# Attention scores as float32 products of four 32-row blocks instead of six stacked bfloat16 parts, with the two halves of a tile in different steps

## The chip, the cores and the metric

The kernel runs on one core of one Trainium2 chip. The metric is device microseconds (us) of one execution. A core has engines that run their own instruction queues in order and wait for each other by semaphores: TensorE (PE, matrix products; its weight loads are shown apart as PEld), VectorE (DVE), ScalarE (ACT), GpSimd (POOL) and SyncE (SP, which issues transfers). TensorE's results land in eight PSUM banks.

## The reference

A "macaron" block over x of shape (8, 512, 128): half a mixture-of-experts feed-forward, attention, and the feed-forward again.

```python
x = x + 0.5 * ffn(layernorm(x))          # top-1 router, 16 experts, gelu, 128 -> 512 -> 128
x = x + attn(layernorm(x))
x = x + 0.5 * ffn(layernorm(x))
# attn: 8 query heads of 16, 4 key/value heads, rotary embedding, per-head directional bias
scores = jnp.einsum('bhtd,bhsd->bhts', q, k) * SCALE + head_scales * (qp[..., :, None] * kp[..., None, :])
allowed = (j <= i) & ((j < SINKS) | (j >= i - WINDOW + 1))   # window of 128, 4 sink tokens
attn = softmax(where(allowed, scores, -inf)); out = (attn @ v) @ Wo
```

## The kernel before

Everything is float32 outside the scores. The program has four parts in time: routing of the tokens to slots, the experts, attention (with the second routing woven in), the experts again. The change is in attention.

Attention walks over 8 batches `b` of 4 tiles `t` of 128 tokens. Each engine has a hand-written `step(b)` with a loop over `t`, and its queue runs that text in order. In step `k = 4b + t` the engines work on several tiles at once: `d = k+2` (queries and keys are transposed), `c = k+1` (first scores and their maxima), `k` (scores a second time, turned, so that keys lie on partitions, and their exponentials), `e = k-1` (values), `f = k-2` (normalising and the output projection). At fixed `t` the step also carries work for other batches: `a_project` (query/key/value projection, t of 0 and 1), `r_logit`, `r_ranks`, `r_turn` (router, t of 0, 2 and 3), `a_turn` (t = 3).

A float32 score is built from bfloat16: DVE splits each rotated query and key into three bfloat16 parts (`part`, `part_rest`), lays six of the products' factors side by side (`stack`, 6 x 16 = 96 rows), and PE transposes them (`turn_q`, `turn_k`). `scores` then makes a product of 96 rows per head, `maxima` (DVE, line 1287) takes each row's maximum, `split_max` splits the negated maximum into three bfloat16 parts, `turn_max` and `max_copy` put them under the queries as 12 more rows, and `turned_scores` makes masks (line 741) and products of 108 rows (line 744), which `exps` (ACT, lines 1025 and 1028) turns into probabilities. `values` (line 775) multiplies them by the values, in four column blocks of 32.

The two score buffers `sc[0]` and `sc[1]` (two banks each) hold the heads of half `h` = 0 and 1. Buffer h is used in turn by the scores of tile c, its maxima, the turned scores of tile k and their exponentials. Four more banks are shared by many steps. A `Bank` makes each user wait until the one before it in program order has been read:

```python
    def take(self, eng, i, sem, reads, wait=lambda eng, s, value: eng.wait_ge(s, value)):
```

Bank 6 goes in a step through `turn_sinks` (released by ACT's `sinks_copy`), `turn_sums` (by DVE's `output`), `a_project` (by ACT's `qkv_copy`), `turn_max` (by `max_copy`). Bank 7 goes through `sink_scores` (released by DVE's `sink_diff`), `project` (by DVE's `add`), `r_logit` and `r_ranks`. The four sink tokens have scores, exponentials and values of their own.

Of the kernel before, what the change touches and what calls it, by code (L numbers as in the profile page):

```python
# [23 lines left out]
P = 128  # L24
# [20 lines left out]
Q_PARTS = (0, 0, 0, 1, 1, 2)  # L45
K_PARTS = (1, 0, 2, 0, 1, 0)
NP = len(Q_PARTS)
KR = NP * HD
MR = KV * 3
# [5 lines left out]
def constants():  # L55
# [24 lines left out]
    add("repeat", sink_of[None, :] == row)  # L80
    tabs16, cols16 = {}, {}
# [20 lines left out]
    rows = np.zeros((MR, KV, T), np.float32)  # L102
    for r in range(MR):
        rows[r, r // 3] = 1.0
    bf16 = mybir.dt.np(BF16)
    return (np.concatenate(list(tabs.values()), 1), at, np.concatenate(list(tabs16.values()), 1).astype(bf16), ath,
            rows.astype(bf16))
# [46 lines left out]
def macaron(nc, x, Wq, Wk, Wv, Wo, head_scales, head_dirs, gate_w, w1, w2, out):  # L154
    cf, at, ch, ath, kr_ones = constants()
    cf_d = nc.inline_tensor(cf, "tables")
    ch_d = nc.inline_tensor(ch, "tables16")
    ones_d = nc.inline_tensor(kr_ones, "max_rows")
    cf_d, ch_d, ones_d = (a.ap() if hasattr(a, "ap") and callable(a.ap) else a for a in (cf_d, ch_d, ones_d))
# [12 lines left out]
    with ctx:  # L172
# [20 lines left out]
        dirs = sb("dirs", [P, H, 3])  # L193
        hs4 = sb("hs4", [P, H])
# [54 lines left out]
        roped = sb("roped", [P, TB, H + KV, HD])  # L249
# [4 lines left out]
        part1 = sb("part1", [P, TB, H + KV, HD], BF16)  # L254
        part2 = sb("part2", [P, TB, H + KV, HD], BF16)
        rest = sb("rest", [P, TB, H + KV, HD])
        qs = sb("qs", [P, TB, H, KR], BF16)
        ks = sb("ks", [P, TB, KV, KR], BF16)
        qT = sb("qT", [KR + MR, KV, G, TB, P], BF16)
        kT = sb("kT", [KR + MR, KV, TB, P], BF16)  # L260
# [3 lines left out]
        nm = sb("nm", [P, H])  # L264
        nrest = sb("nrest", [P, H])
        nm3 = sb("nm3", [P, G, KV, 3], BF16)
# [15 lines left out]
        b4h = b4[:, :].bitcast(BF16)  # L282
        b6h = b6[:, :].bitcast(BF16)
# [58 lines left out]
        a_stacked = sem("a_stacked")  # L342
# [3 lines left out]
        q_turned = sem("q_turned")  # L346
        q_copied = sem("q_copied")
        k_turned = sem("k_turned")
        k_copied = sem("k_copied")
# [4 lines left out]
        nm_split = sem("nm_split")  # L354
# [18 lines left out]
        N_WEIGHTS = 7  # L373
# [61 lines left out]
        def rotate(v, link, u):  # L435
# [99 lines left out]
        def _(pe):  # L535
# [155 lines left out]
            def turn_q(n, t, bb, b, d):  # L691
                pe.wait_ge(a_stacked, bb * 2 + (t // 2 + 1))
                bank4.take(pe, b, q_copied, lambda b: b * TB + d + 1)
                for h in range(H):
                    last = turn(b4h[0:KR, P * h:P * (h + 1)], qs[:, t, h, :], identb)  # L695
                last.then_inc(q_turned, 1)

            def turn_k(n, t, b, d):
                bank4.take(pe, b, k_copied, lambda b: b * TB + d + 1)
                for j in range(KV):  # L700
                    last = turn(b4h[0:KR, P * j:P * (j + 1)], ks[:, t, j, :], identb)
# [892 lines left out]
```

## Time and profile before

| | |
|---|---|
| time, median of 3 runs | 569.04 us (568.12 to 569.41) |
| the profiled execution | 568.94 us, span 567.1 us |
| PE busy, PEld busy | 450.0 us (79%), 304.1 us (54%) |
| DVE, ACT, POOL busy | 347.2 us (61%), 319.2 us (56%), 226.6 us (40%) |
| chain that ended last | PE 47%, DVE 26%, issue 9%, ACT 8% |

The span runs from the first to the last instruction of the program, and the 1.8 us between it and the execution's time lie around it. Shares are of the whole span. Busy time of PE counts a matmul until its result has landed, so neighbours overlap. Attention lies between about 160 us and 457 us.

### The profile page before, as it was taken

What the parts mean: (1) busy time and instruction counts of PE and PEld (TensorE: products, weight loads), DVE (VectorE), ACT (ScalarE), POOL (GpSimd) and SP (SyncE); (2) the same over time, 40 slices, a digit from 0 to 9 for tenths busy, and PEclk for the clock granted to TensorE, in tenths of its full rate; (3) what the DMA queues carried; (4) which work ended last, traced back from release to release, by engine and by line L of the source; (5) the groups of instructions that cost most, each with busy time, mean ns of one, the idle gap of its engine ahead of it and who ended that gap; (6) DMA issues with size and microseconds to landing.
All of it is one profiled execution on the core that took longest, in us unless ns stands there. A gap on an engine that the chain in (4) does not pass through costs nothing.

```text
span 567.1 us, 11013 instructions
## 1 busy us (share of the span) xinstructions
PE 450.0 (79%) x3044; PEld 304.1 (54%) x3044; DVE 347.2 (61%) x1848; ACT 319.2 (56%) x651; POOL 226.6 (40%) x270
## 2 busy tenths in 40 slices
PE   4455499999365688889798888988898957999990
PEld 3344277777223465556565555655565524777770
DVE  4766223342228787898979899899877662234320
ACT  4345054444134568696877878778697732444430
POOL 3677304545734132150525417134221450054555
PEclk9999999999777579999999999999899977999996
DMA  8831245554335200000000000000000012556430
GB/s 282 263 147 49 74 121 165 165 176 138 114 88 173 84 2 1 2 20 2 20 11 25 15 8 24 15 27 10 30 12 21 27 43 75 152 163 167 154 117 31
DMA packets 44697, 45.54 MB, mean 80 GB/s; under 512 B 4919, under 2 KB 34128, under 8 KB 44616
## 3 DMA queue, kind: packets, MB, share of 16 engines
q1 hardware_dynamic: 40040, 36.74, 21.6%
q0 software_dynamic: 4608, 8.22, 4.3%
q8 instruction: 22, 0.36, 0.3%
q14 instruction: 27, 0.22, 0.1%
HBM read 29.22 MB, written 19.17 MB: 85 GB/s over the span
## 4 chain that ended last, share of the span: by engine, by line
PE 47%; DVE 26%; issue 9%; ACT 8%; POOL 4%; DMA 3%; SPq 1%; POOLq 0%; DVEq 0%; ACTq 0%
PE sc L607 12%; PE b L617 12%; DVE junk L1287 8%; PE b L775 2%; PE sc L741 2%; PE sc L715 2%; POOL slots L1484 2%; PE sc L744 2%; PE b L596 2%; PE b L631 2%; ACT qT L1033 2%; PE b L562 2%; PE sc L543 1%; ACT qT L1013 1%; ACT xn L901 1%
## 5 line engine op out<-in xcount | busy, mean ns | idle before, releaser
L1287 DVE CUSTOM_DVE_ANT_0 junk<-sc,cht 128x256 bf16<-128x256 f32 (+1 forms) x256 | 82.4, 383 | 11.2 <-PE sc L715 10.6
L1484 POOL DMA_INDIRECT slots<-pay,slot_i x64 | 65.2, 1019 | 33.4 <-issue 17.1
L952 ACT ACTIVATE hT<-sc 128x320 f32<-128x320 f32 x128 | 56.0, 438 | 38.7 <-PE sc L607 27.8
L607 PE MATMUL sc<-enT,w1s 128*128 128x320 f32 x256 | 74.0, 433 | 0.8 <-DVE enT L1251 0.4
L617 PE MATMUL b<-hT,w2s 128*128 128x320 f32 x256 | 73.8, 432 | 0.0
L1504 POOL DMA_INDIRECT out<-yrow,ytok x40 | 39.0, 974 | 54.4 <-DVE yrow L1261 44.6
L1504 POOL DMA_INDIRECT x<-yrow,ytok x40 | 38.9, 974 | 54.3 <-DVE yrow L1261 44.5
L741 PE MATMUL sc<-cht 128*128 128x512 bf16 (+1 forms) x128 | 46.2, 366 | 17.0 <-DVE mx L1287 16.6
L607 PEld LDWEIGHTS sc<-enT,w1s 128*128 128x128 f32 x256 | 47.5, 190 | 19.8 <-issue 1.7
L1243 DVE TENSOR_SCALAR en<-rows 128x128 f32<-128x128 f32 (+1 forms) x80 | 22.5, 360 | 57.3 <-DMA rows<-slots 57.0
L617 PEld LDWEIGHTS b<-hT,w2s 128*128 128x128 f32 x256 | 47.4, 190 | 17.7
L1025 ACT ACTIVATE probs<-sc 128x1024 f32<-128x1024 f32 x48 | 49.1, 1025 | 9.9 <-PE sc L744 9.7
L959 ACT COPY yT<-b 128x320 f32<-128x320 f32 x32 | 13.6, 426 | 71.8 <-PE b L617 37.4
L744 PE MATMUL sc<-qT,kT 108*128 108x256 bf16 x224 | 46.4, 280 | 0.0
L1261 DVE SCALAR_TENSOR_TENSOR yrow<-b,rows 128x128 f32<-128x128 f32 x80 | 22.2, 344 | 38.9 <-PE b L631 38.9
L1013 ACT COPY qT<-b 96x1024 bf16<-96x1024 bf16 x32 | 32.3, 1008 | 19.6 <-PE b L695 17.9
L1546 POOL COPY vaug<-vall 128x64 f32<-128x64 f32 x32 | 9.6, 302 | 81.4 <-PE b L785 70.4
L543 PE MATMUL sc<-cht 128*128 128x512 bf16 x42 | 15.3, 519 | 28.5 <-DMA slots<-pay,slot_i 16.4
L901 ACT ACTIVATE xn<-xall,nbias,rstd 128x128 f32<-128x128 f32 x64 | 27.3, 486 | 18.7 <-DVE nbias L1156 18.5
L1474 POOL TENSOR_TENSOR arstd<-aveps,nhalf 128x4 f32<-128x4 f32 x8 | 10.9, 1360 | 66.1 <-DVE aveps L1151 66.1
L715 PE MATMUL sc<-kT,qT 96*128 96x256 bf16 (+1 forms) x256 | 32.0, 271 | 2.4 <-ACT kT L1018 2.4
L1033 ACT COPY qT<-b 12x1024 bf16<-12x1024 bf16 x32 | 32.2, 1005 | 1.4 <-PE b L751 0.5
(165 smaller groups left out, 961.9 us busy)
## 6 DMA issues: line engine op xcount, KB each, us to landing
w1s<-in_L_ffn_w SPq DMA_DIRECT2D x32, 256.0 KB, 3.0
w2s<-in_L_ffn_w SPq DMA_DIRECT2D x32, 256.0 KB, 2.7
slots<-fresh SPq DMA_DIRECT2D x16, 330.0 KB, 5.0
rows<-slots SPq DMA_DIRECT2D x16, 330.0 KB, 3.3
xall<-in_L_attn_x SPq DMA_DIRECT2D x8, 256.0 KB, 4.2
xall<-x SPq DMA_DIRECT2D x8, 256.0 KB, 2.8
out<-xall SPq DMA_DIRECT2D x8, 256.0 KB, 2.3
slots<-pay,slot_i POOLq DMA_INDIRECT x64, 2.4
```

The source lines that it names most:

```text
L607: mm(hid[f], w1s[a][:, P * f:P * (f + 1)], enT[:, :, HALF * a:HALF * (a + 1)], start=True, stop=True).then_inc(e_hid, 1)
L617: last = mm(yps[a], w2s[a][:, f, :], hT[a][:, f, :], start=(f == 0), stop=(f == FC - 1))
L715: last = mm(bank[:, g, lo:2 * P], qT[0:KR, j, g, t, :], kT[0:KR, j, t - 1:t + 1, :] if t else kT[0:KR, j, t, :], start=(g == 0), stop=(g = ...
L741: mm(bank[:, lo:], identb, tab16["turned_window"].rearrange("p (b q) -> p b q", b=2)[:, lo:].unsqueeze(2).to_broadcast([P, 2 - lo, G, P]), ...
L744: last = mm(bank[:, kb], kT[:, j, t - 1 + kb, :], qT[:, j, :, t, :], start=False, stop=(kb == 1), skip_group_check=True)
L952: nc.scalar.activation(hT[a][:, f, :], hid[f], ACT.Gelu_apprx_tanh).then_inc(e_gelu, 1)
L1013: nc.scalar.copy(qT[0:KR, :, :, td, :].rearrange("r k g q -> r (k g) q"), b4h[0:KR, :].rearrange("r (h q) -> r h q", h=H)).then_inc(q_copi ...
L1025: nc.scalar.activation(probs[t % 2][:, 2 * h:2 * h + 2].rearrange("p j b g q -> p j (b g q)"), sc[h][:], ACT.Exp).then_inc(st_exp, 1)
L1033: nc.scalar.copy(qT[KR:KR + MR, :, :, tc, :].rearrange("r k g q -> r g k q"), b6h[KR:KR + MR, 0:G * P].rearrange("r (g q) -> r g q", g=G). ...
L1287: ins = v.tensor_tensor_reduce(junk[:, H // 2 * h + i, lo:], sc[h][:, i // G, 2 * P * (i % G) + lo:2 * P * (i % G + 1)], tab16["window"][: ...
L1484: gp.indirect_dma_start(out=slots_d[phase], out_offset=bass.IndirectOffsetOnAxis(ap=slot_i[s][:, t:t + 1], axis=0), in_=pay[s][:, t, :], i ...
L1504: gp.indirect_dma_start(out=to, out_offset=bass.IndirectOffsetOnAxis(ap=ytok[u][:, c:c + 1], axis=0), in_=yrow[u][:, c, :], in_offset=None ...
```

## The change

Queries and keys stay float32. They are written after the rotation into `qk`, 32 columns apart per head, so that one transposition of 128 columns (`turn_qk`) gives four heads in four blocks of 32 partitions, 16 rows of each filled. The negated maximum is written by DVE straight into a 17th column of the query's block (`most`), the keys have a one there, and `turn_max`/`max_copy` transpose and copy the queries again with that row. `score` and `turned_score` are float32 products of 16 and 17 rows, each in the block of its head `j`. `cross(n, t, h, m, u)` emits four scores of half h of tile n alternating with four turned scores of the other half of tile m, so that neighbours in the queue lie in different blocks and banks. `masks` is the mask part of the old `turned_scores`. `sink_scores` becomes two products of 128 rows with a block-diagonal copy `kd` of the sink keys, made on POOL (`sink_keys`).

The halves of a tile move apart: step k now does the turned scores of half 1 of tile e = k-1 beside the scores of half 0 of tile c, and those of half 0 of tile k beside the scores of half 1 of tile c. `part`, `part_rest`, `stack` and the splitting in `split_max` leave DVE; `q_copy` and `k_copy` become one `qk_copy`. At the start DVE rotates and bends the first half batch itself (`first_batch`), and POOL clears the three `qk` buffers before its first scatter. `Wq` and the head directions are loaded in two pieces each.

```diff
-Q_PARTS = (0, 0, 0, 1, 1, 2)
-K_PARTS = (1, 0, 2, 0, 1, 0)
-NP = len(Q_PARTS)
-KR = NP * HD
-MR = KV * 3
+PITCH = 32
+KR = HD + 1
+QBUF = 3
...
+            def turn_qk(n, t, bb, b, d):
+                pe.wait_ge(a_bent, bb + 2 if bb else t // 2 + 1)
+                bank4.take(pe, b, qk_copied, lambda b: b * TB + d + 1)
+                for i in range(G + 1):
+                    last = turn(b4[:, P * i:P * (i + 1)], qk[bb % QBUF][:, t, KV * i:KV * (i + 1), :].rearrange("p j w -> p (j w)"), ident)
+                last.then_inc(qk_turned, 1)
+
+            def masks(n, t, h, more):
+
+                if more:
+                    pe.wait_ge(s_maxed, (n + 1) * 2 + h + 1)
+                lo = 0 if t else 1
+                for jj in range(2):
+                    bank = sc[h][:, jj, :].rearrange("p (b g q) -> p b g q", b=2, g=G)
+                    mm(bank[:, lo:], identb, tab16["turned_window"].rearrange("p (b q) -> p b q", b=2)[:, lo:].unsqueeze(2).to_broadcast([P, 2 - lo, G, P]),
+                       start=True, stop=False, skip_group_check=True)
+
+            def scores_wait(n, h):
+
+                pe.wait_ge(qk_copied, n + 1)
+                wait(pe, st_exp, n * 2 + h - 3)
+
+            def score(t, j, g):
+
                 lo = 0 if t else P
+                at = slice(PITCH * j, PITCH * j + HD)
+                bank = sc[j // 2][:, j % 2, :].rearrange("p (g k) -> p g k", g=G)
+                return mm(bank[:, g, lo:2 * P], qkT[at, t, g, :], qkT[at, t - 1:t + 1, G, :] if t else qkT[at, t, G, :],
+                          start=(g == 0), stop=(g == G - 1), skip_group_check=True)
+
+            def turned_score(n, t, j, kb):
+
+                at = slice(PITCH * j, PITCH * j + KR)
+                bank = sc[j // 2][:, j % 2, :].rearrange("p (b g q) -> p b g q", b=2, g=G)
+                return mm(bank[:, kb], qkT[at, t - 1 + kb, G, :], qmT[n % 2][at, :, :], start=False, stop=(kb == 1), skip_group_check=True)
+
+            def cross(n, t, h, m, u):
+
+                if has(n, TILES):
+                    scores_wait(n, h)
+                if has(m, TILES):
+                    pe.wait_ge(nm_copied, m + 1)
+                for i in range(2):
                     for jj in range(2):
+                        if has(n, TILES):
+                            last_s = score(t, 2 * h + jj, i)
+                        if has(m, TILES) and (u or i):
+                            last_t = turned_score(m, u, 2 * (1 - h) + jj, i)
+                if has(n, TILES):
+                    last_s.then_inc(s_ready, 1)
+                if has(m, TILES):
+                    last_t.then_inc(st_ready, 1)
...
-                for h in range(H):
-                    last = mm(cols[:, h, :], qT[0:KR, h // G, h % G, t, :], kT[0:KR, h // G, 0, 0:SINKS],
-                              start=(t > 1 and h == 0), stop=(h == H - 1), skip_group_check=True)
+                pe.wait_ge(a_sinks, b0 + 1)
+                for g in range(G):
+                    last = mm(cols[:, KV * g:KV * (g + 1)], qkT[:, t, g, :], kd[b0 % 2][:, :, :], start=(t > 1 and g == 0), stop=(g == G - 1), skip_group_check=True)
...
-                pe.wait_ge(nm_split, n + 1)
+                pe.wait_ge(nm_ready, n + 1)
                 bank6.take(pe, b, nm_copied, lambda b: b * TB + d + 1)
                 for g in range(G):
-                    last = turn(b6h[KR:KR + MR, P * g:P * (g + 1)], nm3[:, g].rearrange("p k c -> p (k c)"), identb)
...
-                    if has(c, TILES):
-                        scores(c, tc)
+                    if has(e, TILES):
+                        masks(e, te, 1, has(k, TILES))
+                    cross(c, tc, 0, e, te)
+                    if has(c, TILES) and tc:
+                        sink_scores(tc, b)
...
+                    if has(k, TILES):
+                        masks(k, t, 0, has(c, TILES))
+                    cross(c, tc, 1, k, t)
+                    if has(f, TILES):
+                        turn_out(f, b, t - 2)
+                    if has(e, TILES) and te:
+                        sink_product(te, be)
+                    if has(f, TILES):
+                        project(f, b, t - 2)
...
+            def qk_copy(d, td):
+                act.wait_ge(qk_turned, d + 1)
+                nc.scalar.copy(qkT[:, td].rearrange("p i q -> p (i q)"), b4[:, 0:(G + 1) * P]).then_inc(qk_copied, 1)
...
-                nc.scalar.copy(qT[KR:KR + MR, :, :, tc, :].rearrange("r k g q -> r g k q"),
-                               b6h[KR:KR + MR, 0:G * P].rearrange("r (g q) -> r g q", g=G).unsqueeze(2).to_broadcast([MR, G, KV, P])).then_inc(nm_copied, 1)
+                nc.scalar.copy(qmT[c % 2][:].rearrange("p g q -> p (g q)"), b6[:, 0:G * P]).then_inc(nm_copied, 1)
...
                     if has(f, TILES):
                         sums_copy(f)
+                    if has(e, TILES):
+                        exps(e, te, 1)
+                    if has(d, TILES):
+                        qk_copy(d, td)
                     if has(e, TILES) and te:
                         sinks_copy(e, (b + (t - 1) // TB) * ST + te)
-                    if has(d, TILES):
-                        q_copy(d, td)
...
+                    if t == 0 and has(b - 2, B):
+                        r_exps(b - 2 + B)
+                    if t < 2 and has(b + 2, B):
+                        qkv_copy(b + 2, t)
+                    if has(c, TILES) and tc:
+                        sink_exps(tc, b)
                     if has(c, TILES):
                         max_copy(c, tc)
...
+                most = qk[n // TB % QBUF][:, t, 0:H, HD]
                 if t:
                     dve.wait_ge(sink_ready, b * ST + t)
                     link(v.tensor_reduce(nsink[:, :], sinks, X, ALU.max, negate=True))
-                    link(v.scalar_tensor_tensor(nm[:, :], mx[:, :], -1.0, nsink[:, :], ALU.mult, ALU.min))
+                    ins = v.scalar_tensor_tensor(most, mx[:, :], -1.0, nsink[:, :], ALU.mult, ALU.min)
...
+                ins.then_inc(nm_ready, 1)
...
+                dve.wait_ge(nm_ready, b * TB + t + 1)
+                v.tensor_tensor(psd[:], sinks, qk[b % QBUF][:, t, 0:H, HD].unsqueeze(2).to_broadcast([P, H, SINKS]), ALU.add).then_inc(ps_diff, 1)
```

Code written in another order is shown as rows of the built programs: line, operation, output <- inputs, shape, and the semaphores waited for.

**PE, the step with t = 2, from the scores of tile c to the values of tile e.** Before (L715 scores, L757 `turn_sinks`, L727 `sink_scores`, L695 `turn_q`, L741 and L744 `turned_scores` of half 0 of tile k, L792 `turn_sums`):

```order
L715 MATMUL sc<-kT,qT 128x256 [waits st_exp]
L715 MATMUL sc<-kT,qT 128x256 x3
L757 MATMUL b<-cft,psk 64x128 [waits a_qkv_copied,ps_exp]
L727 MATMUL b<-kT,qT 128x4 [waits x_added]
L727 MATMUL b<-kT,qT 128x4 x7
L695 MATMUL b<-cht,qs 96x128 [waits o_copied,a_stacked]
L695 MATMUL b<-cht,qs 96x128 x7
L741 MATMUL sc<-cht 128x512 [waits s_maxed,nm_copied]
L744 MATMUL sc<-qT,kT 128x256 x2
L741 MATMUL sc<-cht 128x512
L744 MATMUL sc<-qT,kT 128x256 x2
L792 MATMUL b<-cft,ou 128x128 [waits ps_copied,u_copied]
```

After (L707 `score` and L714 `turned_score`, the last two of eight in `cross`; L742 `sink_scores`, L755 `turn_sinks`, L684 `turn_qk`, L790 `turn_sums`, L773 `values`, L694 `masks`):

```order
L707 MATMUL sc<-qkT 128x256
L714 MATMUL sc<-qmT,qkT 128x256
L742 MATMUL b<-kd,qkT 128x16 [waits a_sinks,x_added]
L742 MATMUL b<-kd,qkT 128x16
L755 MATMUL b<-cft,psk 64x128 [waits nm_copied,ps_exp]
L684 MATMUL b<-cft,qk 128x128 [waits o_copied,a_bent]
L684 MATMUL b<-cft,qk 128x128 x2
L790 MATMUL b<-cft,ou 128x128 [waits ps_copied,u_copied]
L790 MATMUL b<-cft,ou 128x128
L773 MATMUL b<-probs,vaug 32x256 [waits st_exp,u_copied,v_copied]
L773 MATMUL b<-probs,vaug 32x256 x7
L694 MATMUL sc<-cht 128x512 [waits s_maxed]
```

`values` now stands ahead of the masks of half 0 of tile k, and `turn_sums` ahead of it waits for `ps_copied`, which ACT raises after the exponentials that the `cross` just above makes possible.

**PE, the end of the step with t = 0.** Before (L562 `r_logit`, L798 `turn_out`, L751 `turn_max`, L785 `sink_product`, L803 `project`, L687 `a_project`, L763 `sink_values`):

```order
L562 MATMUL b<-gwT,xnT 128x16 [waits ps_diff,r_xnT]
L562 MATMUL b<-gwT,xnT 128x16 x3
L798 MATMUL b<-cft,on 128x128 [waits k_copied,o_normed]
L751 MATMUL b<-cht,nm 12x128 [waits o_normed,nm_split]
L751 MATMUL b<-cht,nm 12x128
L785 MATMUL b<-pskT,vsink 128x256 [waits a_vsink,ps_copied]
L803 MATMUL b<-wo,oT 128x128 [waits r_diff,o_copied]
L687 MATMUL b<-wqkv,anT 128x256 [waits nm_copied,a_xnT]
L687 MATMUL b<-wqkv,anT 128x256
L763 MATMUL b<-vaug,cft 64x128 [waits v_copied,x_added]
```

After (L796 `turn_out`, L783 `sink_product`, L801 `project`, L676 `a_project`, L551 `r_logit`, L749 `turn_max`, L761 `sink_values`, L694 the next step's `masks`):

```order
L796 MATMUL b<-cft,on 128x128 [waits qk_copied,o_normed]
L783 MATMUL b<-pskT,vsink 128x256 [waits a_vsink,ps_copied]
L801 MATMUL b<-wo,oT 128x128 [waits ps_diff,o_copied]
L676 MATMUL b<-wqkv,anT 128x256 [waits o_normed,a_xnT]
L676 MATMUL b<-wqkv,anT 128x256
L551 MATMUL b<-gwT,xnT 128x16 [waits x_added,r_xnT]
L551 MATMUL b<-gwT,xnT 128x16 x3
L749 MATMUL b<-cft,qk 128x128 [waits a_qkv_copied,nm_ready]
L749 MATMUL b<-cft,qk 128x128
L761 MATMUL b<-vaug,cft 64x128 [waits v_copied,r_diff]
L694 MATMUL sc<-cht 128x256 [waits s_maxed]
L694 MATMUL sc<-cht 128x256
```

`turn_max` has moved behind `project`, `a_project` and `r_logit`, and waits for `a_qkv_copied`.

**ACT, the step with t = 0.** Before (L1013 `q_copy`, L1028 `exps`, L1018 `k_copy`, L1009 `out_copy`, L1033 `max_copy`, L918 `r_exps`, L1040 `sink_exps`, L988 and L989 `qkv_copy`):

```order
L1013 COPY qT<-b 96x8x128 [waits q_turned]
L1028 ACTIVATE probs<-sc 128x2x256 [waits pv_ready,st_ready]
L1018 COPY kT<-b 96x4x128 [waits k_turned]
L1028 ACTIVATE probs<-sc 128x2x256 [waits pv_ready,st_ready]
L1009 COPY oT<-b 128x128 [waits wo_ready,o_turned]
L1033 COPY qT<-b 12x2x4x128 [waits nm_turned]
L918 ACTIVATE lexp<-ldiff 128x64 [waits r_diff]
L1040 ACTIVATE psk<-psd 128x2x16 [waits ps_turned,ps_diff]
L923 COPY pay<-xall 128x4x128 [waits scattered3]
L988 COPY qkv<-b 128x384 [waits a_roped,a_qkv]
L989 COPY vall<-b 128x128
```

After (L1020 and L1023 `exps`, of half 1 of tile e and half 0 of tile k; L1013 `qk_copy`, L1002 and L1003 `sinks_copy`, L916 `r_exps`, L1028 `max_copy`):

```order
L1020 ACTIVATE probs<-sc 128x1024 [waits pv_ready,st_ready]
L1013 COPY qkT<-b 128x384 [waits qk_turned]
L1002 COPY pskT<-b 32x128 [waits pv_ready,ps_turned]
L1003 COPY pskT<-b 32x128
L1023 ACTIVATE probs<-sc 128x2x256 [waits pv_ready,st_ready]
L1009 COPY oT<-b 128x128 [waits wo_ready,o_turned]
L916 ACTIVATE lexp<-ldiff 128x64 [waits r_diff]
L988 COPY qkv<-b 128x384 [waits a_roped,a_qkv]
L989 COPY vall<-b 128x128
L1034 ACTIVATE psk<-psd 128x2x16 [waits ps_turned,ps_diff]
L1028 COPY qmT<-b 128x256 [waits nm_turned]
```

`qkv_copy` has moved ahead of `max_copy`, and stands behind `r_exps`, which waits for the router's logits of the same step; `sinks_copy` stands behind the exponentials of half 1 of tile e.

## Rows read from the trace of the kernel before

**Rows 1.** The page: span, busy tenths of PE in 40 slices, granted clock.

```profile
span 567.1 us, 11013 instructions
...
PE   4455499999365688889798888988898957999990
...
PEclk9999999999777579999999999999899977999996
```

**Rows 2.** Windows, 40 us of attention: length, busy PE, PEld, DVE, ACT, POOL; clock, DMA.

```profile
240.00:280.00 40.00, 35.40 (x337) 23.37 (x335) 35.83 (x196) 32.92 (x66) 13.36 (x20) 1.00 0.05 15
```

**Rows 3.** The chain that ended last, in order of time: start us, us, what.

```profile
290.00 0.88 PE sc L715 x8
...
324.12 0.88 PE sc L715 x8
```

**Rows 4.** Timeline of DVE, one step: start us, us, engine, line, operation, count.

```profile
308.17 0.41 DVE L1287 CUSTOM_DVE_ANT_0 junk<-sc,cht 128x256 bf16<-128x256 f32 x1
...
309.55 0.41 DVE L1287 CUSTOM_DVE_ANT_0 junk<-sc,cht 128x256 bf16<-128x256 f32 x1
...
311.04 0.19 DVE L1298 TENSOR_REDUCE nsink<-b 128x8 f32<-128x32 f32 x1
311.26 0.17 DVE L1299 SCALAR_TENSOR_TENSOR nm<-mx,nsink 128x8 f32<-128x8 f32 x1
...
312.35 0.18 DVE L1315 TENSOR_TENSOR psd<-b,nm 128x32 f32<-128x32 f32 x1
```

**Rows 5.** Timeline of PE, the same step, with idle time before and its end.

```profile
309.77 0.38 PE L741 MATMUL sc<-cht 128*128 128x512 bf16 x1 [0.65 <-DVE mx L1287]
309.98 0.38 PE L744 MATMUL sc<-qT,kT 108*128 108x256 bf16 x2
...
310.64 0.38 PE L792 MATMUL b<-cft,ou 128*128 128x128 f32 x2
...
312.11 1.07 PE L775 MATMUL b<-probs,vaug 128*32 128x256 f32 x16
313.11 0.33 PE L798 MATMUL b<-cft,on 128*128 128x128 f32 x1
...
315.11 0.46 PE L803 MATMUL b<-wo,oT 128*128 128x128 f32 x2 [0.71 <-DVE base L1197]
```

**Rows 6.** Timeline of PE and PEld in narrow windows at line 775.

```profile
312.11 0.42 PE L775 MATMUL b<-probs,vaug 128*32 128x256 f32 x4
312.11 0.16 PEld L775 LDWEIGHTS b<-probs,vaug 128*32 128x32 f32 x8 [0.21 <-issue]
```

**Rows 7.** Groups by line and form: count, busy us, mean ns, idle before.

```profile
L1025 ACT ACTIVATE probs<-sc 128x1024 f32<-128x1024 f32 x48 | 49.1, 1025 | 9.9 <-PE sc L744 9.7
...
L1013 ACT COPY qT<-b 96x1024 bf16<-96x1024 bf16 x32 | 32.3, 1008 | 19.6 <-PE b L695 17.9
...
L1348 DVE COPY qs<-part 128x384 bf16<-128x384 bf16 x32 | 8.6, 268 | 0.0
...
L988 ACT COPY qkv<-b 128x384 f32<-128x384 f32 x16 | 7.7, 479 | 15.9 <-PE b L687 15.9
...
L1002 ACT COPY pskT<-b 32x128 f32<-32x128 f32 x24 | 6.1, 254 | 2.4 <-PE b L757 2.3
...
L1339 DVE CAST part<-rest 128x768 bf16<-128x768 f32 x8 | 4.4, 551 | 0.0
```

**Rows 8.** Timeline of PE: projection and router logits.

```profile
295.00 1.06 PE L562 MATMUL b<-gwT,xnT 128*128 128x16 f32 x8
...
306.25 1.10 PE L687 MATMUL b<-wqkv,anT 128*128 128x256 f32 x4 [0.63 <-ACT qT L1033]
```

**Rows 9.** Timelines of ACT and PE at the start of attention, and of POOL at 16 us.

```profile
178.41 1.01 ACT L1013 COPY qT<-b 96x1024 bf16<-96x1024 bf16 x1 [2.57 <-PE b L695]
182.57 1.03 PE L715 MATMUL sc<-kT,qT 96*128 96x128 bf16 x8 [2.44 <-ACT kT L1018]
...
16.73 1.17 POOL L1484 DMA_INDIRECT slots<-pay,slot_i  x1 [5.53 <-DMA slots<-fresh]
```

More of the change, by code:

```diff
@@ L101, in constants @@
         o += c
-    rows = np.zeros((MR, KV, T), np.float32)
-    for r in range(MR):
-        rows[r, r // 3] = 1.0
     bf16 = mybir.dt.np(BF16)
-    return (np.concatenate(list(tabs.values()), 1), at, np.concatenate(list(tabs16.values()), 1).astype(bf16), ath,
-            rows.astype(bf16))
+    return np.concatenate(list(tabs.values()), 1), at, np.concatenate(list(tabs16.values()), 1).astype(bf16), ath
 class Count:
@@ L689, in a_project @@
                 last.then_inc(a_qkv, 1)
-            def turn_q(n, t, bb, b, d):
-                pe.wait_ge(a_stacked, bb * 2 + (t // 2 + 1))
-                bank4.take(pe, b, q_copied, lambda b: b * TB + d + 1)
-                for h in range(H):
[L695 to L701, printed above, removed]
-                last.then_inc(k_turned, 1)
@@ L984, in qkv_copy @@
                 act.wait_ge(a_qkv, bb * 2 + half + 1)
-                wait(act, a_roped, bb * 2)
+                wait(act, a_roped, bb * 2 - 1)
+                if bb == 1 and not half:
+                    act.wait_ge(a_first, 1)
                 ps = b6[:, :].rearrange("p (u h d) -> p u h d", u=2, d=HD)
@@ L1089, in step @@
                         r_copy(b - 1 + B)
-                    if t < 2 and has(b + 2, B):
-                        qkv_copy(b + 2, t)
+                    if t == 3 and has(b + 3, B):
+                        anT_copy(b + 3)
             def closing():
@@ L1400, in step @@
                     if has(f, TILES):
-                        output(f)
-                    if t == 3 and has(b + 2, B):
-                        bend(b + 2)
+                        add(f)
+                    if t == 3 and b > -2 and has(b + 2, B):
+                        dve.wait_ge(a_roped, (b + 2) * 2 + 1)
+                        bend(b + 2, slice(0, TB))
                     if t == 2 and has(b - 1, B):
@@ L1410, in step @@
                         r_place(b - 2 + B, (b - 2) % PAYS)
-                    if t == 0 and has(b + 1, B):
-                        part_rest(b + 1)
-                    if t == 3 and has(b + 2, B):
-                        part(b + 2)
                     if t == 0 and has(b - 2, B):
```

233 lines of the change are left out of this document (83 added, 150 removed).

## The prediction

> **What bounds the kernel now.** I read the page first, to see where PE is short of work and where its clock is granted in full. After slice 14 (213 us) attention runs at the full clock, PE busy eight or nine tenths; from 142 to 213 us the slices show 5 or 7 tenths of the clock, and PE busy 0 to 9 tenths [rows 1]. Then one window inside attention: in 40 us DVE is busy 35.8, PE 35.4, ACT 32.9, at clock 1.00 [rows 2]. Three engines are near their limit, DVE nearest. Then the chain, for the length of a batch: the scores that open the step t = 0 start at 290.00 and again at 324.12, so four tiles take 34.1 us, 8.5 a step [rows 3]. Last, the timelines of one step, for durations and for what PE waits for: it waited 0.65 us for DVE's maxima ahead of the masks and 0.71 for a vector operation ahead of the projection [rows 5]. Today's step is DVE's queue, with little air in it.
>
> **What the change takes away.** On DVE thirteen groups go: nine of `part`, `part_rest` and `stack` (the largest 8.6 us, the smallest 4.4) and four of the splitting of the maximum, 83.3 us in all [rows 7], or 10 a batch. On ACT three copies a tile go, two of about 1.0 us and a smaller one that I take at 0.58 (the row of `q_copy` stands for the two [rows 7]); a copy of 384 float32 columns (0.48) and one of 256 (about 0.38) come, which saves 1.7 us a tile. If DVE's or ACT's work set the step, that would be a large gain. The question is whether the new order lets them show.
>
> **What a new product costs.** No row shows products in row blocks of 32. The nearest is `values`, float32 in four column blocks: its eight products stand as 16 matmuls (each float32 product is two) and take 1.07 us from the first start to the last end; the first four alone take 0.42, so each four more add 0.215, the time of one; and eight weight loads lie within 0.16 us [rows 5, 6]. Four blocks work side by side there. A `cross` has eight products of 256 columns, also 16 matmuls in four blocks, so I take 1.07, plus 0.09 for the gap that stands between line 744's last columns (311.80 + 2 x 0.11) and 312.11, plus 0.08 because a load of 128 float32 columns is longer than one of 32: 1.25 us. Below, it can't well be under 0.6, what four bf16 products cost now; above, loads one after the other at 0.11 us, as in the router's eight loads [rows 8], give 2.1, and matmuls one after the other 3.8. I take 1.25, by the row that also has four blocks.
>
> The Trainium skill bears on this twice. "TensorE: Matmul & The Clock Gate", in Part 3 on row and column tiling, gives 3.07 times for four row blocks, not 4; that would make a `cross` 0.26 us longer, about 16 us over the run, inside my range. "TensorEngine Tiling (Array Packing)", under Key Properties, says that a change of tiling mode drains the array; the trace agrees with a gap of 0.09 us, and the new order changes mode four more times a step, which by that gap is 0.36 us a step.
>
> **What moves: the step as one chain.** The new queues, read against each other, make nearly everything in a step wait in turn. For t = 2, from the end of the masks at its top, on durations of [rows 4, 5, 7]:
>
> - `cross` with the scores of tile c half 0 and the turned scores of tile e half 1: 1.25
> - ACT: exponentials of tile e half 1, 1.03; `qk_copy` 0.48; `sinks_copy`, two of 0.25, 0.51. Bank 6 makes `turn_sums` wait for the last
> - PE: `turn_sums` 0.3, `values` 1.00 (312.11 to 313.11), masks 0.42, second `cross` 1.25. The masks could go as soon as the maxima of half 0 are made, but stand behind `values`
> - DVE: maxima of half 1, 1.4 (four, from 308.17 to 309.55, where the fifth starts); the sinks' maximum and the smaller of both, 0.4; `sink_diff` 0.2
> - PE: `project`, which bank 7 holds until `sink_diff` is done, 0.4; `turn_max` 0.25; the next step's masks 0.42.
>
> The sum is 9.3, and with about 0.05 at each of five handovers (an estimate) 9.5 us. The other work (DVE's output, PE's transposes, ACT's other exponentials, POOL's rotation) fits in the waits.
>
> The four steps then differ. At **t = 2** `r_ranks` waits for `add`, which waits for the projection: +0.8, 10.3. At **t = 3** the maxima are of half length and there are no sinks (-1.0), but `r_turn` and `a_turn` wait for ACT's normalising and `max_copy` (+1.1): 9.6. At **t = 1** tile e is the first of its batch, with half the exponentials and values and no sinks (-1.4), but `turn_max` waits for `a_project` (0.9 and 0.2 to land) and for the copy that frees bank 6 (0.7): 9.8. At **t = 0** `a_project` (1.10) and `r_logit` (1.06) [rows 8] stand ahead of `turn_max`, and `turn_max` waits for `qkv_copy`, which stands on ACT behind `r_exps`, which waits for DVE's first two routing operations on those logits: 0.9 + 0.9 + 0.6 + 0.3 + 0.7 + 0.1 for `sink_values`, less 0.4 for shorter masks: 12.6. A batch becomes 42.3 us against 34.1, +8.2.
>
> Three batches have all of this (+24.6) and batch 5 all but `a_turn` (+7.6). Batch 1 has no router logits yet (+7.0), batch 0 has no router and empty early stages (+2.5), batches 6 and 7 have no projections, but the last also closes half a tile later (+6.4 and +7.0). Together +55. At the start, four us come back: between the first `q_copy` at 178.41 and the first scores at 182.57 stands now a chain of two copies and two transpositions, of which one copy stays [rows 9]. **568.9 + 55 - 4 = 620 us.** The execution profiled is within 0.1 us of the median of the runs, so the sum holds for both.
>
> Costed at nothing: clearing `qk` on POOL is covered by its 5.53 us of idle ahead of the first scatter [rows 9]; uncovered it would cost up to 5. One more transfer on SP's queue early in the routing is waited for by nothing until attention. The first rotation that DVE takes over was already DVE's for the other half. `sink_keys` on POOL has three steps before its use.
>
> **The rivals.** *The step stays set by engine work (faster).* The place is the pair of crosses: if the chain were under 8.5 us, by more than 1.0 less than I find, DVE's 10 us a batch would show, and PE would lead with about 26 of issue a batch, 29 with today's share of air (34.1 / 31). That is 5 a batch less: 568.9 - 36 - 4 = about 528. For it: DVE is the fullest engine [rows 2]. Against it: without both crosses the chain still has 7 us, each from a row, and every wait in it stands in the queues. *The crosses are cheap, nothing else differs:* at 0.6 each the chain is 1.3 shorter, 40 us over 31 steps: 580. *The blocks don't work side by side:* loads in turn, +0.85 a cross and +53: 673; matmuls in turn, +2.6 a cross and +160: 780. Against it: line 775's rounds [rows 6]. *The clock falls:* PE would be busy some two thirds of a step, about what it was before 213 us, where the clock was at its lower level of 1.2 GHz much of the time [rows 1]. The chain holds 5 us of PE work a step; at 1.2 GHz in half the steps that is +75: 695.
>
> **Chances and range.** Chain as summed, 0.59 (its own range 600 to 645, by 0.5 us a step either way); cheap crosses 0.06; blocks in turn 0.11 (mostly loads); lower clock 0.08; engine work 0.16. What a measurement can tell from no change is about 0.2%, 1.1 us. Faster 0.16, the same 0.02 (taken from the chain), slower 0.82. The range from 580 to 695 leaves out the faster case and the matmuls in turn, 0.2 together.
>
> **What would show it.** Right: from one `sink_values` to the next about 42 us in the middle of attention; ahead of `turn_sums` (L790) PE idle about 1 us until ACT's `pskT`, ahead of `project` (L801) more than 1 us until DVE's `psd`, ahead of `turn_max` (L749) at t = 0 about 1.5 until ACT's `vall`; a `cross` of L707 and L714 1.1 to 1.3 us from first start to last end; DVE busy near 265 us in all and ACT near 264, with the span longer all the same. Wrong: a `cross` near 2 us or more (blocks in turn), or granted clock below 0.9 through attention, or steps of 8 us with PE never waiting in those three places.

## The result and the profile after

The changed kernel takes 754.5 us (median of 10 runs, 750.18 to 757.21) against 568.71: a ratio of 1.3252, 95% interval 1.3214 to 1.329. The direction was as forecast, the size was not: 620 us, at most 695, had been predicted. The profiled execution lasted 754.64 us with a span of 752.7.

The page of the changed kernel, as in [rows 1]: span, busy time by engine, granted clock in 40 slices.

```profile
span 752.7 us, 10869 instructions
...
PE 598.3 (79%) x3140; PEld 360.1 (48%) x3140; DVE 296.6 (39%) x1541; ACT 263.5 (35%) x619; POOL 225.8 (30%) x284
...
PEclk9999999968555555757657656756656756599997
```

ACT lost what was forecast (319.2 to 263.5 us), DVE less (347.2 to 296.6; 265 had been forecast). And PE's row of the clock stays between 5 and 7 tenths from about 188 to 658 us, where the kernel before had nines for most of attention [rows 1]. Windows show the two levels of the clock apart (1.00 is 2.4 GHz, 0.50 is 1.2 GHz), and a whole batch in the middle (columns as in [rows 2]):

```profile
349.60:363.30 13.70, 10.64 (x97) 6.71 (x98) 6.71 (x37) 6.37 (x14) 2.45 (x4) 1.00 0.02 7
363.30:394.00 30.70, 25.32 (x130) 14.54 (x133) 10.34 (x53) 8.54 (x22) 5.37 (x7) 0.50 0.04 13
...
368.00:425.70 57.70, 46.20 (x286) 26.11 (x285) 25.02 (x132) 20.43 (x49) 13.36 (x19) 0.65 0.03 10
```

A batch takes 57.7 us, not 34.1 [rows 3] and not the 42.3 forecast. In the stretch of 30.7 us at 0.50 (1.2 GHz) TensorE was busy 25.3 us, a share no smaller than in the 13.7 us at 2.4 GHz ahead of it. DVE is busy 25 of 57.7 us and no longer near its limit.

The timeline of PE around there, as in [rows 5]; the first four rows stand at the lower clock, the next five at the upper, the row at 367.47 behind its fall, and the last two are `sink_values` of neighbouring batches:

```profile
341.87 0.58 PE L707 MATMUL sc<-qkT 16*128 16x128 f32 x1
...
342.89 1.07 PE L714 MATMUL sc<-qmT,qkT 17*128 17x256 f32 x4
...
346.03 0.66 PE L790 MATMUL b<-cft,ou 128*128 128x128 f32 x2 [1.07 <-ACT pskT L1003]
346.62 1.94 PE L773 MATMUL b<-probs,vaug 128*32 128x256 f32 x16
...
354.17 0.48 PE L707 MATMUL sc<-qkT 16*128 16x256 f32 x1
...
354.94 0.38 PE L714 MATMUL sc<-qmT,qkT 17*128 17x256 f32 x1
...
357.41 0.41 PE L790 MATMUL b<-cft,ou 128*128 128x128 f32 x2 [1.07 <-ACT pskT L1003]
357.75 1.07 PE L773 MATMUL b<-probs,vaug 128*32 128x256 f32 x16
...
362.61 0.46 PE L801 MATMUL b<-wo,oT 128*128 128x128 f32 x2 [1.52 <-DVE psd L1303]
...
367.47 0.66 PE L749 MATMUL b<-cft,qk 128*128 128x128 f32 x2 [1.49 <-ACT vall L989]
368.06 0.69 PE L761 MATMUL b<-vaug,cft 4*64 4x128 f32 x2
...
425.75 0.69 PE L761 MATMUL b<-vaug,cft 4*64 4x128 f32 x2
```

The three waits stand where they were forecast and nearly as long: 1.07 us ahead of `turn_sums` (about 1), 1.52 ahead of `project` (over 1), 1.49 ahead of `turn_max` at t = 0 (about 1.5). A `cross` at the full clock lasts from 354.17 to 355.32, 1.15 us, as forecast (1.25, shown by 1.1 to 1.3); at the lower clock one lasts 2.1 (341.87 to 343.96), and `values` 1.94 instead of 1.07. So the chain is there, and its products are stretched. The Trainium skill ("TensorE: Matmul & The Clock Gate", Part 3 on row and column tiling) gives 3.07 times for four row blocks. From first start to last end the trace roughly agrees: 1.15 us against the 3.8 estimated for matmuls one after the other is 3.3 times; but the 0.26 us that the forecast made of the page's figure did not come.

The longest waits inside attention (192 to 600 us), by engine that waited: total us, times, longest.

```profile
DVE junk L1281 <- PE sc L707: 152.3, 57, 5.8
...
PE b L801 <- DVE psd L1303: 30.5, 20, 2.0
...
PE b L790 <- ACT pskT L1003: 22.6, 21, 1.1
...
PE b L749 <- ACT vall L989: 12.6, 12, 1.5
```

DVE waits for PE five times as long as PE waits for DVE's `psd`. Of the chain that ended last PE now has 68% of the span, where it had 47% before:

```profile
PE 68%; DVE 9%; issue 8%; ACT 5%; DMA 5%; POOL 3%; SPq 1%; POOLq 0%; DVEq 0%; ACTq 0%
```

PE sets most of the pace, much of it at 1.2 GHz.

### The profile page after: what moved, and what is told of

It reads as the page before. It is cut to its first block, busy times and chain, and to the rows that moved or that the text cites. A ratio compares the mean times of both kernels' runs of the same rounds, so it can differ in the third digit from the quotient of the medians.

```text
span 752.7 us, 10869 instructions
## 1 busy us (share of the span) xinstructions
PE 598.3 (79%) x3140; PEld 360.1 (48%) x3140; DVE 296.6 (39%) x1541; ACT 263.5 (35%) x619; POOL 225.8 (30%) x284
## 4 chain that ended last, share of the span: by engine, by line
PE 68%; DVE 9%; issue 8%; ACT 5%; DMA 5%; POOL 3%; SPq 1%; POOLq 0%; DVEq 0%; ACTq 0%
PE sc L707 12%; PE sc L596 9%; PE b L606 9%; PE sc L694 6%; PE b L773 6%; DVE junk L1281 3%; PE sc L714 3%; DMA slots<-pay,slot_i 3%; PE b L676 3%; PE b L801 3%; PE b L790 2%; PE b L742 2%; PE b L749 2%; ACT probs L1020 2%; PE b L684 1%
## 5 line engine op out<-in xcount | busy, mean ns | idle before, releaser
L707 PE MATMUL sc<-qkT 16*128 16x256 f32 (+1 forms) x512 | 103.4, 543 | 0.8 <-ACT qkT L1013 0.8
L714 PE MATMUL sc<-qmT,qkT 17*128 17x256 f32 x448 | 103.6, 594 | 0.0
L1020 ACT ACTIVATE probs<-sc 128x1024 f32<-128x1024 f32 x48 | 49.1, 1023 | 146.6 <-PE sc L714 146.6
L707 PEld LDWEIGHTS sc<-qkT 16*128 16x128 f32 x512 | 63.6, 281 | 48.1 <-issue 41.5
L714 PEld LDWEIGHTS sc<-qmT,qkT 17*128 17x128 f32 x448 | 58.6, 284 | 3.2 <-issue 1.3
L694 PE MATMUL sc<-cht 128*128 128x512 bf16 (+1 forms) x128 | 56.1, 539 | 0.6 <-DVE mx L1281 0.6
L1473 POOL DMA_INDIRECT out<-yrow,ytok x40 | 38.9, 973 | 54.3 <-DVE yrow L1254 44.6
L773 PE MATMUL b<-probs,vaug 128*32 128x256 f32 x448 | 50.8, 590 | 0.0
L801 PE MATMUL b<-wo,oT 128*128 128x128 f32 x64 | 20.5, 415 | 36.2 <-DVE psd L1303 33.3
L1438 POOL TENSOR_TENSOR rstd<-veps,nhalf 128x4 f32<-128x4 f32 x11 | 11.4, 1035 | 111.2 <-DVE veps L1144 111.2
L1438 POOL TENSOR_TENSOR arstd<-aveps,nhalf 128x4 f32<-128x4 f32 x8 | 8.2, 1027 | 110.2 <-DVE aveps L1144 110.2
L790 PE MATMUL b<-cft,ou 128*128 128x128 f32 x64 | 19.5, 404 | 25.1 <-ACT pskT L1003 25.1
```

What stands on the lines that cost most here:

```text
L694: mm(bank[:, lo:], identb, tab16["turned_window"].rearrange("p (b q) -> p b q", b=2)[:, lo:].unsqueeze(2).to_broadcast([P, 2 - lo, G, P]), ...
L707: return mm(bank[:, g, lo:2 * P], qkT[at, t, g, :], qkT[at, t - 1:t + 1, G, :] if t else qkT[at, t, G, :], start=(g == 0), stop=(g == G - ...
L714: return mm(bank[:, kb], qkT[at, t - 1 + kb, G, :], qmT[n % 2][at, :, :], start=False, stop=(kb == 1), skip_group_check=True)
L773: last = mm(b5[2 * HD * j:2 * HD * (j + 1), 0:G * P], vaug[:, t - 1 + kb, j, :], probs[t % 2][:, j, kb].rearrange("p g q -> p (g q)"), sta ...
L801: mm(b7[:, 0:D], oT[:, :], wo[:, :], start=True, stop=True).then_inc(wo_ready, 1)
L1020: nc.scalar.activation(probs[t % 2][:, 2 * h:2 * h + 2].rearrange("p j b g q -> p j (b g q)"), sc[h][:], ACT.Exp).then_inc(st_exp, 1)
```

## The experiments

Theory A: the chain as summed, and the waits in it lower TensorE's clock. Theory B: the clock also follows how much of the array a product fills, and a score product fills 16 or 17 rows of its 32. Theory C: something else lowers the clock, or the chain's sum was wrong.

"Seven batches" in this table is the stretch from the first `sink_values` (line 761 of the changed kernel, once a batch) to the eighth, read from windows of each run; the clock is its mean there, as a share of 2.4 GHz. e1 to e12 are one execution each, the others medians of four or more. The kernel before ran beside each group, at 568.3 to 573.5 us.

| run | time, us | seven batches, us | PE busy in them | clock in them |
|---|---|---|---|---|
| before | 568.71 | 231.90 | 201.23 | 0.98 |
| after | 754.5 | 400.90 | 329.98 | 0.61 |
| e1_fill | 706.0 | 359.00 | 318.18 | 0.82 |
| e2_wide | 723.94 | 372.90 | 298.38 | 0.71 |
| e3_sinks_first | 725.67 | 372.70 | 312.80 | 0.65 |
| e4_cross_early | 727.66 | 372.90 | 338.82 | 0.58 |
| e7_full_fill | 657.26 | 313.90 | 281.68 | 0.97 |
| e5_early_wide | 631.0 | 289.60 | 241.18 | 0.87 |
| e6_early_kick | 713.39 | 359.00 | 324.43 | 0.64 |
| e8_max_first | 620.34 | 271.50 | 231.12 | 0.92 |
| e9_deferred | 589.38 | 250.00 | 219.12 | 0.95 |
| e10_deferred_narrow | 641.43 | 296.00 | 274.00 | 0.74 |
| e11_deferred_fill | 579.42 | 240.10 | 220.25 | 1.00 |
| e12_spread | 585.25 | 245.90 | 213.59 | 0.96 |
| e13_spread_fill | 579.41 | 241.40 | 222.49 | 0.98 |
| e14_spread2_fill | 573.21 | 234.10 | 220.08 | 0.99 |
| e15_spread2_fill2 | 573.34 | 235.80 | 215.93 | 0.98 |

**Idle products in the waits.** The cut shows `fill` and its use in `turn_sums`; two more places stand in the forecast.

```diff
+            def fill(n, into, start=True):
+                for _ in range(n):
+                    mm(into, identb, cht[:, 0:256], start=start, stop=True, skip_group_check=True)
...
                 pe.wait_ge(u_copied, n + 1)
+                fill(8, b5[:, 256:512])
                 bank6.take(pe, b, o_normed, lambda b: b * TB + d + 1)
```

> Twenty idle bf16 products of 128 rows and 256 columns a step stand where TensorE waits (8 ahead of the wait of turn_sums, 8 ahead of sink_product, 4 ahead of turn_max from t = 2 on in the first batch), written to unused columns, so the output stays. Theory A (the step is the serial chain as summed, and the clock falls because TensorE does too little in the waits): clock above 0.9 through attention, a batch 42 to 47 us, 620 to 660 us in all. Theory C (something else lowers the clock): clock stays near 0.65 in attention, and 4.3 us more work a step at 1.2 GHz makes it 755 to 850 us.

The clock rose to 0.82 (0.80 in a middle batch of 54.7 us) and 49 us went, though TensorE had more to do. That speaks against C. It is not the 0.9 and 620 to 660 us of A: the waits at t = 0 and 1 ahead of `turn_max` were still empty.

**Wider rows.**

```diff
-                at = slice(PITCH * j, PITCH * j + KR)
+                at = slice(PITCH * j, PITCH * j + PITCH)
```

The same in `score`; GpSimd also clears the queries' 17th column before each rotation.

> Both score products take all 32 rows of their block instead of 16 and 17 (the rest are zeros), with the same columns and the same waits. Theory A (the waits lower the clock): no change, 745 to 765 us, clock 0.65 in attention. Theory B (the clock falls because the products use few rows of the array): clock in attention above 0.85 and the time below 700 us.

Neither: zeros as further rows, at the same columns and waits, raised the clock from 0.61 to 0.71 and took 31 us away. A alone falls, and B alone is too small for it: both waits and rows count. Two batches of e2, the first and the fourth, show where the gain lies:

```profile
192.20:236.80 44.60, 35.68 (x265) 19.30 (x264) 18.43 (x99) 17.09 (x40) 8.31 (x16) 0.81 0.00 1
343.70:402.40 58.70, 47.79 (x286) 26.86 (x285) 24.43 (x132) 20.42 (x49) 13.43 (x21) 0.65 0.03 10
```

The first two batches of the changed kernel take 58.4 and 59.4 us, those of e2 44.6 and 49.8. From the third batch on, with all of the router's work in the step, the wide rows alone change next to nothing (57.1, 58.7 and 57.2 us against 57.7, 57.7 and 58.4).

**Two links taken out of the chain.** `sinks_copy` ahead of `qk_copy` (e3); with it the masks and second cross ahead of `values` (e4).

```diff
+                    if has(k, TILES):
+                        masks(k, t, 0, has(c, TILES))
+                    cross(c, tc, 1, k, t)
                     if has(e, TILES):
                         values(e, te)
-                    if has(k, TILES):
-                        masks(k, t, 0, has(c, TILES))
-                    cross(c, tc, 1, k, t)
```

> ScalarE copies the turned sinks ahead of the turned queries and keys, so that turn_sums waits one copy of 0.48 us less. If the chain as summed sets the step: 0.48 us less a step over 28 to 31 steps, 13 to 15 us: 738 to 743 us, and the wait ahead of turn_sums falls from 1.07 to 0.6 us. If TensorE's own work at 1.2 GHz sets it: no change beyond 3 us.

> As e3_sinks_first, and the masks and the second cross of a step stand ahead of the values of tile e, which then run while VectorE makes the maxima of half 1. If the chain sets the step: besides the 14 us of e3_sinks_first the values' 1.0 us at the full clock and 1.9 at half leave the chain in each step, 30 to 55 us more: 685 to 715 us at the same clock, less if the clock rises with TensorE's share of work. If TensorE's own work sets it: as e3_sinks_first.

e3 gave back 29 us, twice the link's length; the clock rose with it from 0.61 to 0.65, which the forecast left out. Of PE's waits there, in the view of rows above:

```profile
PE b L790 <- ACT pskT L1003: 8.5, 13, 0.7
```

The wait went from 22.6 to 8.5 us in all. e4 should have given 30 to 55 more and gave nothing. Its window over the seven batches, columns as before, shows why:

```profile
192.40:565.30 372.90, 338.82 (x1950) 192.10 (x1949) 157.60 (x849) 135.40 (x316) 74.55 (x113) 0.58 0.03 9
```

TensorE was busy 91% of the time, against 82% in the changed kernel, and had the lowest clock of all. With most of the waits gone (ahead of `project` 4.0 us from 300 to 460 us, 14.5 in e3) its work, mostly at 1.2 GHz, sets the step. The Trainium skill ("TensorE: Matmul & The Clock Gate", Part 1) says that the clock is set by how busy the engine has been. With the profile's busy time as the measure this row doesn't agree with that taken alone, and the measurement decides.

**The chain at the full clock.** The wide rows and more fills, in the changed kernel's own order.

```diff
+                    if has(f, TILES):
+                        pe.wait_ge(o_copied, f + 1)
+                        fill((12, 8, 4, 4)[t], b4[:, 0:256])
                     if has(c, TILES):
                         turn_max(c, b, t + 1)
```

> The changed kernel in its own order, with the 32-row products of e2_wide and the fills of e1_fill, and more of them (12, 8, 4, 4 at t = 0, 1, 2, 3) ahead of turn_max, so that TensorE works in every long wait and should keep 2.4 GHz. If the chain was summed rightly and only the clock was missed: granted clock above 0.95, a batch in the middle 42 to 45 us, 615 to 645 us in all. If the sum itself was too small: a batch near 50 us at the full clock.

One batch in the middle, as a window, and on PE's timeline the masks at the top of its four steps and of the next (t = 1, 2, 3, 0, 1):

```profile
325.20:370.10 44.90, 40.10 (x371) 26.41 (x370) 24.42 (x132) 20.31 (x49) 13.46 (x21) 1.00 0.04 14
```

```profile
325.53 0.39 PE L699 MATMUL sc<-cht 128*128 128x256 bf16 x2
...
335.97 0.59 PE L699 MATMUL sc<-cht 128*128 128x512 bf16 x2
...
346.79 0.59 PE L699 MATMUL sc<-cht 128*128 128x512 bf16 x2
...
357.24 0.59 PE L699 MATMUL sc<-cht 128*128 128x512 bf16 x2
...
370.45 0.39 PE L699 MATMUL sc<-cht 128*128 128x256 bf16 x2
```

At 2.4 GHz the steps are 10.4, 10.8, 10.5 and 13.2 us; forecast were 9.8, 10.3, 9.6 and 12.6. Each is 0.5 to 0.9 longer. The chain of this batch, followed back from its end, runs through the links that were summed (crosses, exponentials, `sinks_copy`, `values`, maxima, `project`, `turn_max`), and has fills on it, line 683, 3.5 us in all:

```profile
327.91 0.87 PE b L683 x8
...
334.90 0.87 PE b L683 x8
...
346.28 0.45 PE b L683 x4
...
353.71 0.87 PE b L683 x8
...
355.63 0.44 PE b L683 x4
```

That is more than the 2.6 us by which the batch is above 42.3. So the chain of a middle batch was summed about rightly; the clock was missed. The whole, 657 us, lies above the 645 forecast here, because the first and last batches take 44 us too (below).

**Both in the shorter order, and a push at the start.** e5 is e4's order with the wide rows; e6 is e4's order with e1's fills at the start alone (`if n < TB: fill(8, ...)` ahead of `turn_sums`, and `if e < TB + 2` ahead of `sink_product`; the last stands at 264 us, in the second batch).

> The order of e4_cross_early with the 32-row products of e2_wide. In e4 TensorE was busy 49 of 54.6 us a batch and still at the lower clock, so by theory A (waits lower the clock) the wide rows change nothing: 715 to 735 us. Theory B (the clock follows how much of the array is at work, so rows and time at work both count): clock above 0.9, a batch 35 to 40 us, 580 to 620 us.

> The order of e4_cross_early with the narrow products, and e1_fill's fills in the first batch of attention alone. If the order has two lasting states, in which the full clock makes the step short and the short step keeps the clock: a batch of 35 to 38 us after the fills end, 580 to 620 us. If narrow products fall back whatever came before: 54 us a batch after the fills, 700 to 725 us.

e5's seven batches:

```profile
193.50:483.10 289.60, 241.18 (x1950) 143.01 (x1949) 155.39 (x849) 135.79 (x316) 75.40 (x125) 0.87 0.04 11
```

The same number of matmuls in the same order as e4, with zero rows added: 0.87 instead of 0.58, 97 us less (631, a little over the range of B), and a smaller busy share (83%). So the rows count. In e6 the clock stood at 1.00 from 224 to 240 us, with the fills, and from 272 to 280, behind the last; from the third batch on (286 us) it took 54.7 us a batch at 0.59, like e4. So the full clock at the start does not last in this order, and the idea of two lasting states falls for it.

**The rest of the chain.** e8 puts `turn_max` ahead of `project`, `a_project` and `r_logit`, and `max_copy` ahead of `qkv_copy`:

```diff
+                    if has(c, TILES):
+                        turn_max(c, b, t + 1)
                     if has(f, TILES):
                         project(f, b, t - 2)
```

> As e5_early_wide, and turn_max stands ahead of the projections and the router's logits, with max_copy ahead of the other copies on ScalarE. By the chain this takes the wait for the projected copy out of the steps t = 0 and t = 1, 3 to 4 us a batch at the same clock: 24 to 32 us less than e5_early_wide. If something else ends those steps: the same as e5_early_wide.

10.7 us less, not 24 to 32: the wait for the projected copy is gone (4.6 us in two batches of e5), but the wait for `sinks_copy` (4.8 us in both) and DVE's routing at t = 2 end the steps there. e9 moves the tail of a step past the next step's waits, and the router's logits and ranks to bank 4:

```diff
+                    if has(k, TILES):
+                        turn_max(k, b, t)
                     cross(c, tc, 0, e, te)
+                    if has(k - 3, TILES):
+                        project(k - 3, b, t - 3)
...
                     cross(c, tc, 1, k, t)
...
+                    if has(c, TILES) and tc:
+                        sink_scores(tc, b)
```

e10 is e9 with the narrow rows of the change, e11 is e9 with `fill(4, b5[:, 256:512])` ahead of `turn_sums`.

> 32-row products, and the tail of a step moved past the next step's waits: turn_max between the next masks and the first cross, the projection behind that cross, the sinks' scores behind the second, the router's logits and ranks in bank 4. By the chain a step is then masks 0.43, cross 1.14, maxima 1.75, and the same again, with 0.25 to 0.5 for turn_max: 7.0 to 7.4 us, where TensorE's own 29 us a batch is as long. If the clock holds, a batch is 30 to 34 us and the whole 555 to 585 us. If the clock falls in spite of that, 36 to 42 us a batch and 590 to 630.

> The order of e9_deferred with the 16- and 17-row products of the change. If the rows at work in the array decide on the clock: well below e9's clock in attention (0.6 to 0.75), a batch above 45 us, 650 to 700 us. If waits alone decide: the clock and the time of e9_deferred within 5 us.

> As e9_deferred with four idle products of 128 rows and 256 columns ahead of turn_sums in every step, 0.43 us a step at the full clock. If e9 keeps the full clock by itself: 0 to 10 us more than e9. If its clock dips: less than e9, down to 560 us.

The seven batches of e9, and then of e10:

```profile
200.70:450.70 250.00, 219.12 (x1955) 132.94 (x1951) 151.98 (x857) 134.56 (x319) 75.26 (x125) 0.95 0.04 13
```

```profile
200.10:496.10 296.00, 274.00 (x1955) 162.46 (x1951) 151.90 (x857) 135.56 (x319) 74.59 (x113) 0.74 0.04 11
```

e9 lies between its two forecasts: the clock holds in most batches and dips to 0.83 in one (40.5 us). Rows alone are worth 52 us here (589 against 641; 650 to 700 had been forecast). With few waits the narrow products still lose the clock, but not everywhere, as two batches of e10 show:

```profile
242.60:293.60 51.00, 48.81 (x284) 28.90 (x280) 21.90 (x121) 20.74 (x49) 9.16 (x15) 0.59 0.02 6
330.70:366.40 35.70, 30.57 (x290) 18.88 (x286) 23.33 (x132) 20.47 (x49) 13.34 (x19) 1.00 0.06 17
```

The second, with narrow rows and without fills, is as long as the batch of e9 in its place (35.8 us, also at 1.00). So the zeros cost no time; and why the narrow products keep the clock there and lose it elsewhere is not shown. e11, with wide rows and fills, holds 1.00 in every batch, and takes 10 us less than e9.

e12 and e13 spread DVE's and ACT's side work (the shift for normalising behind `sink_diff`, the router's means between the maxima), e13 with fills. e14 puts the shift behind `output` and half of that normalising back ahead of the exponentials; e15 halves e14's fills (`fill(2, ...)`).

```diff
                     if has(f, TILES):
                         output(f)
+                    if t == 2 and has(b + 3, B):
+                        dve.wait_ge(a_rstd, b + 4)
+                        shift(amv, arstd, anbias, a_shift)
```

> The order of e9_deferred with VectorE's side work spread: the shift for the projections' normalising behind sink_diff of t = 2 in place of ahead of the maxima (it waited 1.2 us for GpSimd there), the router's means between the two halves' maxima, both normalisings in one piece, a_turn and its copy ahead of r_turn. By the waits seen at those three places in e11_deferred_fill this is 1.4 + 1.5 + 0.8 us a batch at the full clock, 15 to 20 us in all. If the clock now holds without fills: a batch 31 to 33 us, 560 to 572 us. If it dips as in e9_deferred: 570 to 580 us.

> As e12_spread, with the four idle products ahead of turn_sums of e11_deferred_fill. Full clock through attention, a batch 31.5 to 33 us in the middle, 557 to 570 us: at or below the kernel before. If the step is then set by TensorE's own work, the fills cost what they last and e12_spread is up to 10 us faster where its clock holds.

e12 and e13 missed: ACT's normalising at the end of t = 2, now in one piece, stood ahead of the next step's `max_copy`, which PE's timeline of e13 shows at t = 3:

```profile
320.69 0.27 PE L760 MATMUL b<-cft,psk 128*64 128x128 f32 x1 [2.54 <-ACT qmT L1035]
```

> As e13_spread_fill, but the shift for the projections' normalising directly behind output of t = 2, and ScalarE's first half of that normalising ahead of the exponentials again, so that max_copy isn't held up. By the 2.5 us wait seen in e13 and its half clock behind it, 3 us a batch: a batch 31.5 to 33 us in the middle, 560 to 568 us, a little under the kernel before. If another wait takes its place: 575 to 580 us.

> As e14_spread2_fill with two idle products a step in place of four. If TensorE's work sets the step there: 0.2 us less a step, 3 to 7 us less than e14 while the clock holds. If the clock dips without them: 5 to 15 us more.

With that wait gone a batch of e14 in the middle is as short as one of the kernel before:

```profile
268.00:301.60 33.60, 31.86 (x306) 20.32 (x302) 23.48 (x132) 20.36 (x49) 12.44 (x20) 1.00 0.05 16
```

e14 takes 573.21 us, 1.0089 times the kernel before (1.0059 to 1.012), and e15 573.34, 1.0101 times (1.0058 to 1.0144): 181 us less than the change, and 5 us more than the kernel before. Both missed their forecasts: e14 lies between 560 to 568 and 575 to 580 us, and e15 was to be 3 to 7 us shorter than e14 if TensorE's work set the step, or 5 to 15 longer if the clock dipped. The same batch of e15:

```profile
267.80:301.50 33.70, 31.09 (x298) 19.60 (x294) 23.47 (x132) 20.34 (x49) 12.41 (x20) 1.00 0.05 15
```

TensorE works 0.8 us less in it and it is not shorter; over the seven batches its wait ahead of `turn_sums` grew from 5.6 to 9.7 us instead. So the fills lie in a wait and cost nothing that can be seen, and TensorE's work, though it is busy 31.9 of 33.6 us in e14, does not set the step by itself: ACT's `sinks_copy` is still in the chain.

## Why the prediction was wrong

**The step that failed** is that the chain was summed "on durations of [rows 4, 5, 7]". These were measured at clock 1.00, and the new step does not keep that clock: 0.61 over seven batches, which is 78% of the time at 1.2 GHz ((1 - 0.61) / 0.5). The fall stood there as a rival, with 0.08 and 695 us. It was too cheap ("in half the steps") and much too unlikely. The clue was in the forecast itself, that PE would be about as busy as before 213 us; and it counted busy time alone, not that a bfloat16 product of 96 rows was to become one of 16. By e7 the fall is worth at least 97 us (752.7 less 655.5): e7 still has its fills, and a clock of 0.97.

**Right:** the serial chain, its three waits and their lengths, the cost of a `cross`, the four steps in their order of length, ACT's falling load (263.5 us, 264 forecast), and that the load taken off doesn't show. Four blocks do work side by side: that rival and the cheap cross fall. So does the step set by engine work: in this order the chain is far longer than any engine's share. (The sum for t = 1 comes to 9.9 by its own terms, not 9.8.)

**Also off:** DVE's busy time, 296.6 us where 265 was forecast. The groups that went add up to 83.3 us, but busy time fell by 50.6. Neighbouring operations overlap (the durations of all groups before add up to 417 us, busy time to 347.2), and small operations of the routing now last longer: a copy into `pay` takes 319 ns on average, 179 before.

**Mis-sized:** the first and last batches. I added 2.5 to 7.6 us a batch to these; but e7, at a clock of 0.89 to 1.00, takes 43.7 and 44.2 us for the first two of the seven and 45.4 and 44.4 for the last two, where the kernel before takes 32.7, 33.4, 32.3 and 31.3. The chain hardly shortens when the router or the projections are missing; that other waits end it there is likely, but not traced. They grew by 11 to 13 us each: with the fills in e7 that is most of the 37 us between its 657 and 620. How much of it the fills are is open; by the 3.5 us above it is at most some 25 us over seven batches (an estimate).

**The gain that could have been hoped for** (DVE's work taken away) is lost to the order of the queues first, since DVE's work was not what the new step waited for, and then to the clock. e14 shows that neither is forced by the products: in another order, with their rows filled and idle products in a wait, a step is as short as before. It is no shorter, though DVE is busy only 23.5 us of a batch of 33.6 there: the step is still a chain through PE, ACT and DVE, with little air left on PE.

What stays open: why narrow products keep the full clock in one batch of e10 and not in others, whether e14 needs the wide rows beside its fills (it was not run without them), other block shapes, and the time before the full clock is reached (about 180 to 204 us), which was not worked on.

## What to carry to other kernels

Durations read from a trace hold at the clock at which they were read. Before summing them for a new order, look at what TensorE does in it, in rows of its products as well as in time: products of fewer rows cost the clock here, and all other products with it. When a vector engine is freed, follow the queues first: what was hidden behind it (a copy, a bank handed on, a product that stands ahead of the masks) becomes the step. Zeros as extra rows cost no time here, idle products cost time only where they outlast a wait (e7), and together they gave the clock back.

## What the hardware showed that was not expected

The clock stayed at 1.2 GHz for most of seven batches while TensorE was busy 91% of them (e4), and at 2.4 GHz for most of them at 83% (e5), with the same instructions, where a score product's 16 or 17 rows became 32 by zeros alone. In the deferred order the same edit moves the mean clock from 0.74 to 0.95 (e10, e9), though a single batch with narrow rows ran at 1.00 there.
